# Post-LN decoder layer, tail alone: exp(k+u) by ScalarE's bias, the WKV division in halves, router logits behind the first expert product, a shorter router

**Profile.** The page is one execution under the profiler, slowest core; times in us unless marked ns, Lnnn a source line. Parts: engine busy times, 40 slices in busy tenths (PEclk is TensorE's granted clock), DMA queues, the critical chain, the costliest instruction groups (busy, mean ns, idle before and its releaser), DMA issues.

```text
span 204.0 us, 5090 instructions; the slowest of 8 cores (202.0 to 204.3 us)
## 1 busy us (share of the span) xinstructions
PE 188.9 (93%) x1940; PEld 165.4 (81%) x1940; DVE 146.1 (72%) x426; ACT 110.8 (54%) x248; POOL 87.6 (43%) x99
## 2 busy tenths in 40 slices
PE   3999999999998599999699999999998999999991
PEld 3998796897477498998578999878797999888880
DVE  0679699896899398797798378438679977982212
ACT  3174574643673458787358844377058658762220
POOL 5129999996199991106242166525540000000001
PEclk9999999879999979999979999999999999999999
DMA  7999997615784023500005100579999999600000
GB/s 170 292 321 318 332 342 238 203 34 173 195 250 172 10 100 124 194 1 3 6 3 157 55 25 3 163 200 297 309 311 363 317 337 346 218 0 2 0 0 26
DMA packets 10535, 33.73 MB, mean 165 GB/s; under 512 B 1168, under 2 KB 1808, under 8 KB 10512
## 3 DMA queue, kind: packets, MB, share of 16 engines
q1 hardware_dynamic: 10512, 33.42, 51.4%
HBM read 33.28 MB, written 0.13 MB: 164 GB/s over the span
## 4 chain that ended last, share of the span: by engine, by line
PE 48%; issue 32%; DVE 7%; DMA 6%; POOL 4%; SPq 1%; POOLq 0%
PE bank L427 12%; PE bank L569 7%; DMA slabs<-in_weights 6%; PE bank L542 4%; PE bank L550 4%; POOL wr L1213 3%; PE bank L455 3%; PE bank L436 3%; PE bank L446 2%; PE bank L557 2%; PE bank L494 2%; PE bank L463 2%; PE bank L508 1%; PE bank L504 1%; PE bank L488 1%
## 5 line engine op out<-in xcount | busy, mean ns | idle before, releaser
L427 PE MATMUL bank<-head,slabs 128*128 128x128 f32 x256 | 35.7, 300 | 0.3 <-DMA slabs<-in_weights 0.3
L427 PEld LDWEIGHTS bank<-head,slabs 128*128 128x128 f32 x256 | 34.2, 214 | 1.5 <-DMA slabs<-in_weights 0.5
L1275 PE MATMUL bank<-wr,xr 128*128 128x384 f32 (+1 forms) x144 | 31.4, 367 | 0.0
L1275 PEld LDWEIGHTS bank<-wr,xr 128*128 128x128 f32 x144 | 25.8, 188 | 2.2
L1110 POOL TENSOR_TENSOR rstd<-rstd,powers 128x1 f32<-128x1 f32 x3 | 2.3, 771 | 53.3 <-DVE rstd L1101 53.3
L792 DVE SCALAR_TENSOR_TENSOR kq<-bank,const,kq 128x127 f32<-128x127 f32 (+2 forms) x72 | 18.9, 340 | 0.0
L1429 DVE SCALAR_TENSOR_TENSOR h<-bank,cw,sg 128x96 f32<-128x96 f32 (+1 forms) x48 | 12.4, 322 | 8.8 <-ACT sg L1330 7.5
L972 POOL TENSOR_TENSOR tap_prod<-raw,const 128x508 f32<-128x508 f32 (+2 forms) x15 | 16.0, 1064 | 0.8
L792 DVE SCALAR_TENSOR_TENSOR vv<-bank,const,vv 128x127 f32<-128x127 f32 (+2 forms) x60 | 15.8, 338 | 0.6 <-ACT vv L627 0.6
L569 PE MATMUL bank<-slabs,Y 128*128 128x256 f32 x64 | 15.2, 383 | 0.0
L436 PE MATMUL bank<-slabs,head 128*128 128x512 f32 x32 | 14.7, 592 | 0.0
(11 more groups left out here) (186 smaller groups left out, 417.8 us busy)
## 6 DMA issues: line engine op xcount, KB each, us to landing
slabs<-in_weights SPq DMA_DIRECT2D x36, 512.0 KB, 6.8
slabs<-in_weights SPq DMA_DIRECT2D x12, 384.0 KB, 3.9
more_slabs<-in_weights SPq DMA_DIRECT2D x12, 384.0 KB, 10.3
more_slabs<-in_weights SPq DMA_DIRECT2D x8, 512.0 KB, 8.8
const<-in_table SPq DMA_DIRECT2D x1, 227.5 KB, 6.5
head<-in_head SPq DMA_DIRECT2D x1, 224.0 KB, 2.6
late<-in_late SPq DMA_DIRECT2D x1, 176.0 KB, 10.6
acc<-in_x SPq DMA_DIRECT2D x1, 128.0 KB, 10.3
```

What stands on the lines that cost most here:

```text
L427: last = mm(out[:, a * S:a * S + S], w[:, k, a * P:a * P + P], xT[:, k, :], start=(k == 0), stop=(k == KT - 1))
L1275: last = mm(bank[c % 2][:, 0:n], xr[x][:, k, :], w[y][:, k, :], start=(k == 0 and x == y), stop=(k == KT - 1 and x == 1))
```

**Old kernel.**

| | us |
|---|---|
| median of 3 runs | 206.35 (206.28 to 207.01) |
| the profiled execution, its own time | 206.49 |
| its span on the slowest core (core 4) | 204.3 |
| spans of the eight cores | 202.0 to 204.3 |
| TensorE busy in the span | 188.9 (93%) |
| VectorE busy | 146.1 (72%) |
| ScalarE busy | 110.8 (54%) |
| GpSimd busy | 87.6 (43%) |

**Computes.**

```python
x = _layernorm(x + attention(x))
x = _layernorm(x + wkv(time_decay, time_first, x, ctx))     # k = x, v = ctx, (8, 128, 256)
x = _layernorm(x + ffn(x))

# wkv, without the running maximum that keeps it in range: w = -exp(time_decay), u = time_first
y_t = (aa + exp(u + k_t) * v_t) / (bb + exp(u + k_t))
aa, bb = exp(w) * aa + exp(k_t) * v_t,  exp(w) * bb + exp(k_t)

# ffn: 32 experts of 96 and 16 of 128, top 4 of 32
logits = x @ gate_w.T
rw, scores = softmax(logits), sigmoid(logits)
_, sel = top_k(scores, 4)
w = take(rw, sel); w = w / w.sum(-1)
large = moe(x, Wg, Wu, Wd, scatter(sel, w))                  # silu(x Wg) * (x Wu) * weight, times Wd
small = moe(x, cWg, cWu, cWd, scatter(sel // 2, w))
out = large + 0.05 * small
```

**Patch.** exp(k+u) is made by two ScalarE activations with u as bias, where before VectorE multiplied exp(k) by exp(u) inside the two sums. GpSimd multiplies the result by v. The two sums are then one plain addition each for both halves. The reciprocal and the product behind it go half by half, and TensorE's turn of each half waits for that half only. On TensorE the logits come behind the four products of the first gate chunk that use the high part of x. In the router the copy of the logits and the subtraction of their maximum are gone (the negated maximum is the bias of the exponential), and the product with the mask and its sum are one instruction.

```diff
 # Mix
-        f(self.first[:], self.u, ACT.Exp).then_inc(self.first_set, 1)

 # tensor
-        pe.wait_ge(y_step, 1)
         for k in range(KT):
+            pe.wait_ge(y_step, k + 1)
             last = mm(dbank[:, k * P:k * P + P], num[:, k, :], ident, start=False, stop=(k == KT - 1))
...
-        pe.wait_ge(x_ev, 1)
-        pe.wait_ge(mix.loaded, 16 * mix.nload)
-        for k in range(KT):
-            last = mm(hbank[1][:, 0:NE], xT[:, k, :], gate[:, k, :], start=(k == 0), stop=(k == KT - 1))
-        last.then_inc(logit_done, 1)
         pe.wait_ge(x_hi, 1)
+
+        def logits():
+            pe.wait_ge(x_ev, 1)
+            pe.wait_ge(mix.loaded, 16 * mix.nload)
+            for k in range(KT):
+                last = mm(hbank[1][:, 0:NE], xT[:, k, :], gate[:, k, :], start=(k == 0), stop=(k == KT - 1))
+            last.then_inc(logit_done, 1)
...
                 if (kind, c) == ("gate", 0) and x == 1:
+                    logits()
                     pe.wait_ge(x_lo, 1)

 # scalar
         f(ek[:, :, 1:], by_half(kbank), ACT.Exp).then_inc(ek_done, 1)
+        for k in range(KT):
+            last = f(ekf[:, k], kbank[:, k * S:k * S + S], ACT.Exp, bias=mix.u[:, k:k + 1])
+        last.then_inc(ekf_done, 1)
...
-        act.wait_ge(route, ROUTE_EXP)
-        f(ex[:], ex[:], ACT.Exp).then_inc(ex_done, 1)
+        act.wait_ge(mx_done, 1)
+        f(ex[:], hbank[1][:, 0:NE], ACT.Exp, bias=mx[:]).then_inc(ex_done, 1)

 # vector
-        dve.wait_ge(mix.first_set, 1)
+        dve.wait_ge(ekf_done, 1)
+        v.tensor_tensor(den[:], ekf[:], by_scan(bbank)[:, :, 0:S], ALU.add).then_inc(den_step, 1)
+        dve.wait_ge(scan_done, 3)
+        dve.wait_ge(ekvf_done, 1)
+        v.tensor_tensor(num[:], ekvf[:], by_scan(abank)[:, :, 0:S], ALU.add).then_inc(num_step, 1)
+        dve.wait_ge(den_step, 1)
         for k in range(KT):
-            v.scalar_tensor_tensor(den[:, k], ek[:, k, 1:], first[:, k:k + 1], by_scan(bbank)[:, k, 0:S], ALU.mult, ALU.add
-                                   ).then_inc(den_step, 1)
-        dve.wait_ge(scan_done, 3)
-        for k in range(KT):
-            v.scalar_tensor_tensor(num[:, k], ekv[:, k, 1:], first[:, k:k + 1], by_scan(abank)[:, k, 0:S], ALU.mult, ALU.add
-                                   ).then_inc(num_step, 1)
-        dve.wait_ge(den_step, KT)
-        v.reciprocal(den[:], den[:]).then_inc(den_step, 1)
-        dve.wait_ge(den_step, KT + 1)
-        dve.wait_ge(num_step, 2)
-        v.tensor_tensor(num[:], num[:], den[:], ALU.mult).then_inc(y_step, 1)
+            v.reciprocal(den[:, k], den[:, k]).then_inc(den_step, 1)
+            dve.wait_ge(den_step, k + 2)
+            dve.wait_ge(num_step, 1)
+            v.tensor_tensor(num[:, k], num[:, k], den[:, k], ALU.mult).then_inc(y_step, 1)
...
-        v.tensor_copy(hit[:], logits)
         then(v.tensor_scalar(score[:], logits, SIGMOID_ZERO, SIGMOID_ONE, ALU.max, ALU.min))
         then(v.max(top[:], score[:]))
-        v.tensor_reduce(mx[:], hit[:], AX, ALU.max)
+        v.tensor_reduce(mx[:], logits, AX, ALU.max, negate=True).then_inc(mx_done, 1)
         then(v.max_index(idx[:], top[:], score[:]))
-        then(v.tensor_tensor(ex[:], hit[:], spread(mx[:]), ALU.subtract))
...
-        then(v.tensor_tensor(picked[:], ex[:], mask[:], ALU.mult))
-        then(v.tensor_reduce(total[:], picked[:], AX, ALU.add))
+        then(v.scalar_tensor_tensor(picked[:], ex[:], 1.0, mask[:], ALU.mult, ALU.mult, accum_out=total[:]))

 # gpsimd
         layer_norm_power(gp, rstd, powers, ln, 0)
+        pool.wait_ge(ekf_done, 1)
+        pool.wait_ge(mix.loaded, 16 * mix.nload)
+        gp.tensor_tensor(ekvf[:], ekf[:], val[:], ALU.mult).then_inc(ekvf_done, 1)
         split_lo(pool, gp, "gate", 1, 0)
```

More of the change, by code:

```diff
@@ L1061, in __init__ @@
         self.td, self.u = (const[:, at + i * KT:at + (i + 1) * KT] for i in range(2))
-        self.w, self.first = (sb(n, [P, KT]) for n in ("w", "first"))
+        self.w = sb("w", [P, KT])
         self.late = sb("late", [P, KT * S + KT * NE + NE])
@@ L1066, in __init__ @@
         self.iota = self.late[:, KT * S + KT * NE:]
-        self.loaded, self.w_step, self.clamped, self.first_set = (
-            ctx.enter_context(nc.semaphore(n)) for n in ("mix_loaded", "w_step", "u_clamped", "first_set"))
+        self.loaded, self.w_step, self.clamped = (
+            ctx.enter_context(nc.semaphore(n)) for n in ("mix_loaded", "w_step", "u_clamped"))
         self.nload = 1
@@ L1144, in mix_and_experts @@
     ident = const[:, 0:P]
-    first, val, gate, iota = mix.first, mix.val, mix.gate, mix.iota
+    val, gate, iota = mix.val, mix.gate, mix.iota
     stats, mv, rstd = sb("stats", [P, 6]), sb("mv", [P, 2]), sb("rstd", [P, 1])
     ek, ekv = (sb(n, [P, KT, R]) for n in ("ek", "ekv"))
-    num, den = (sb(n, [P, KT, S]) for n in ("num", "den"))
+    num, den, ekf, ekvf = (sb(n, [P, KT, S]) for n in ("num", "den", "ekf", "ekvf"))
     ring.grow(life)
     xT = sb("x2T", [P, KT, S])
-    score, ex, mask, hit, picked = (sb(n, [P, NE]) for n in ("score", "ex", "mask", "hit", "picked"))
+    score, ex, mask, picked = (sb(n, [P, NE]) for n in ("score", "ex", "mask", "picked"))
     hits = sb("hits", [P, TOP_K, NE])
@@ L1173, in mix_and_experts @@
     ekv_done = sem("ekv_done")
+    ekf_done = sem("ekf_done")
+    ekvf_done = sem("ekvf_done")
     scan_done = sem("wkv_scans")
@@ L1186, in mix_and_experts @@
     ex_done = sem("ex_done")
+    mx_done = sem("mx_done")
     sg_done = sem("sg_done")
@@ L1399, in vector @@
         logits = hbank[1][:, 0:NE]
-        v.tensor_copy(hit[:], logits)
         then(v.tensor_scalar(score[:], logits, SIGMOID_ZERO, SIGMOID_ONE, ALU.max, ALU.min))
         then(v.max(top[:], score[:]))
-        v.tensor_reduce(mx[:], hit[:], AX, ALU.max)
+        v.tensor_reduce(mx[:], logits, AX, ALU.max, negate=True).then_inc(mx_done, 1)
         then(v.max_index(idx[:], top[:], score[:]))
-        then(v.tensor_tensor(ex[:], hit[:], spread(mx[:]), ALU.subtract))
-        assert count[0] == ROUTE_EXP
         dve.wait_ge(mix.loaded, 16 * mix.nload)
@@ L1456, in mix_and_experts @@
     return sync, tensor, scalar, vector, gpsimd
-ROUTE_EXP = 4
-ROUTE_LARGE = ROUTE_EXP + 7
+ROUTE_LARGE = 9
 ROUTE_END = ROUTE_LARGE + 2
```

**Estimate beforehand.** The prediction took two serial stretches, division with turn and router, as bounded by things the diff leaves, such as TensorE's constant products and the table load. It summed -0.35 + 0.25 = -0.1 us to 206.2 us, range 205.4 to 206.9.

**Effect.** Slower: a run takes 0.58% more time than it did.

| | before | changed |
|---|---|---|
| median, us (13 runs each, same sessions) | 207.16 | 208.26 |
| ratio to before, with its 95% interval | | 1.0058 (1.003 to 1.0086) |
| the profiled execution, us | 206.49 | 208.0 |
| its span on the slowest core, us | 204.3 (core 4) | 206.0 (core 6) |
| spans of the eight cores, us | 202.0 to 204.3 | 200.4 to 206.0 |

A forecast was written before the change was run, and what follows sets the result against it.

The forecast's parts named there:

- the division's stretch: Division and turn of y: only the second half's passes stay behind the last product, so the second layer norm starts 0.35 us earlier.
- TensorE's constant products: In the division: they fill TensorE until 144.00 us, so the turn of y starts at most about 0.16 us sooner.
- the logits' place: In the router: logits behind four expert products come 0.74 us later; exponential 0.4 to 0.5 us nearer; h about 0.25 us later.
- the table load: In the router: 1.28 us, behind the exponential and ahead of silu; VectorE's own shorter router stays hidden behind it.
- The way to the other side: In the division: GpSimd's extra product holds up VectorE's sum, nothing gained there, the router's loss stays, about 206.7 us.

**Why the prediction was wrong.**

The forecast was 206.2 us, no change to be measured; the kernel became slower by 0.58% (interval 0.3 to 0.86%). Distances below are counted from a mark, the start of TensorE's product that puts x in its bank just ahead of the division. From there to the last instruction it is 66.00 us before and 67.56 us after.

**The main cause.** The first half of VectorE's product of numerator and reciprocal, both operands in SBUF, met a GpSimd subtraction on SBUF and took 1.85 us in place of 0.29 us; everything behind it in VectorE's order waited. With the divisor moved to PSUM in the changed kernel and nothing else altered, it took 0.29 us inside the same subtraction, and what lies behind the mark fell from 67.56 to 66.13 us. With the subtraction moved away and the operands left in SBUF it took 0.29 us too. The Trainium skill's page "SBUF — State Buffer" has the rule: a VectorE instruction with two SBUF inputs contends with a GpSimd instruction that reads SBUF ("Who interferes with whom"), and the one that starts first gets the shared pair of ports for the whole instruction ("SBUF: two separate sides"). For GpSimd's subtraction the traces agree: 1.85 us with it, 0.29 us without. They do not for every GpSimd instruction: a like product took 0.29 us inside a GpSimd power of 1.05 us (rows at the end).

**That the division's stretch would end 0.35 us earlier.** This is the step that failed: 1.22 us later. The split of the reciprocal and product was priced at fixed overhead alone, from VectorE's rows, and GpSimd's row beside them was not laid over the new start times. In the kernel before GpSimd's subtraction ran from 141.88 to 143.68 us and the product began at 143.67 us; an edit that moved the product forward or the subtraction back by more than some 0.1 us would make them meet. The change did both: the product started 4.27 us behind the mark in place of 5.44, and the subtraction ended at 5.97 us in place of 5.46. Without the collision the sum of this step was near: with the divisor in PSUM the stretch came out 0.32 us shorter than before.

**That TensorE's constant products keep the turn of y from starting more than 0.16 us sooner.** Not binding in the changed kernel, where the turn waited 0.40 us for the first half and 0.70 us for the second. With the divisor in PSUM TensorE did go from its constant products into the turn with no wait shown, but the turn started 5.61 us behind the mark against 5.93 before, 0.32 us sooner and not 0.16: the bound was read from recorded ends, and there the turn's record starts 0.16 us ahead of the recorded end of the constant products. That 0.35 and 0.32 us lie so near is in part luck.

**That the logits' place costs 0.74 us and the exponential comes 0.4 to 0.5 us nearer, net 0.25 us.** Right: from the second layer norm's statistics to the turn of the second chunk's h it is 11.97 us, 0.27 us more than before. With the logits put back ahead of the expert products and the rest of the change kept it was 11.28 us, so their place costs 0.69 us and the shorter router gives 0.42 us.

**That the table load hides the shorter router.** Right. It is still 1.28 us ahead of silu, and h of the first chunk still waits for silu.

**The way to the other side.** GpSimd's additional product was to hold up VectorE's sum, 206.7 us. It did not: it was done at 140.68 us, and the sum started at 141.41 us. What it held up was GpSimd's own subtractions behind it: the last of them ended 0.51 us later than before, counted from the mark. With the product whole and the rest of the change kept, the second layer norm's statistics came 0.40 us later than before; this later subtraction and the earlier product share in that. With the halves alone on the kernel before, and no additional product, they came 0.71 us later.

**A gain that the prediction put at nothing.** Dropping ScalarE's exp(u) ahead of the mark was not in the sum. In the first layer norm GpSimd's power of one element took 0.57 us in place of 0.94, and the stretch from the statistics there to the mark 2.40 us in place of 2.77, on every core. The kernel that has the halves alone and keeps exp(u) has 2.77 us. That exp(u) is the cause is argued and not shown: no run put it back alone.

**The size.** The division lost 1.22 us and the router 0.27 us: 1.49 us of the 1.56 us behind the mark, and the remaining 0.07 us are about what reading spans to 0.1 us allows. Less the 0.37 us gained ahead of the mark the loss is 1.19 us, against 1.2 us by the ratio (0.0058 x 207), in an interval of 0.6 to 1.8 us. The totals of single kernels scatter too much to rank variants that are 0.5 us apart: the mark's own start varies by 5.5 us between cores of one execution of the changed kernel, whose mean granted clocks are 0.961 to 0.987.

**What to carry to other kernels.**

When VectorE work is moved or cut up, lay the running GpSimd instructions over its new start times, and mark each VectorE instruction with both inputs in SBUF (and each cast from SBUF to SBUF). One that landed inside a GpSimd subtraction here paid the rest of that subtraction, however short it was itself (0.29 us became 1.85 us); an operand in PSUM, or GpSimd work in another place, avoided it. GpSimd's powers of 1 and 4 elements per partition did not hold up VectorE (rows below). And where two edits travel together, price each by the wait that ends last: here the later logits ate what the shorter router gave.

**What the runs showed of the hardware.**

By the records, the blocked instruction does its work from slightly ahead of the recorded end of the blocker. Take the end of the VectorE record less its undisturbed length, against GpSimd's recorded end:

| kernel | GpSimd's end, us | VectorE's end less its own length, us | difference |
|---|---|---|---|
| changed | 144.41 | 144.56 - 0.29 = 144.27 | -0.14 |
| before, halves alone | 145.08 | 145.23 - 0.29 = 144.94 | -0.14 |
| changed, GpSimd's subtraction for up 1 moved behind its power (a VectorE cast) | 151.82 | 151.85 - 0.17 = 151.68 | -0.14 |
| changed, product whole | 142.05 | 142.33 - 0.43 = 141.90 | -0.15 |

So the wait is inside the record, which therefore shows as busy time, with no releaser: the profile's idle column does not tell of it. A record far above the mean of its form is the sign.

It also goes the other way, in the kernel before already. VectorE's subtraction of two SBUF tensors starts first, and GpSimd's power of one element takes 0.82 us; at the end of the kernel, alone, it takes 0.55 us. Timelines of core 4, near 146 and near 200 us:

```profile
145.67 0.56 DVE L1213 TENSOR_TENSOR wr<-slabs,wr 128x384 fp32r<-128x384 f32 x1
145.82 0.82 POOL L1110 TENSOR_TENSOR rstd<-rstd,powers 128x1 f32<-128x1 f32 x1 [2.13 <-DVE rstd L1101]
```

```profile
200.60 0.55 POOL L1110 TENSOR_TENSOR rstd<-rstd,powers 128x1 f32<-128x1 f32 x1 [50.39 <-DVE rstd L1101]
```

The layer norm waits for that power, so the subtraction put there to fill the wait seems to lengthen it by 0.27 us. The first layer norm bears it out: where VectorE's subtraction started 0.05 us ahead of the power, the power took 0.94 us, and in the changed kernel, where it started 0.09 us behind, 0.57 us.

That same row shows a limit: VectorE's subtraction of two SBUF tensors lay inside the power and took its usual 0.56 us. The attention part of the kernel before has both cases for one form, a product of `xg` with itself, inside GpSimd's power of 4 elements per partition and inside its product of 512 elements (core 4):

```profile
91.85 1.05 POOL L1031 TENSOR_TENSOR rms<-ms,powers 128x4 f32<-128x4 f32 x1
92.12 0.29 DVE L922 SCALAR_TENSOR_TENSOR prod<-xg 128x128 f32<-128x128 f32 x1
...
125.26 1.04 POOL L349 TENSOR_TENSOR xg<-xg,rms 128x512 f32<-128x512 f32 x1
125.33 1.12 DVE L922 SCALAR_TENSOR_TENSOR prod<-xg 128x128 f32<-128x128 f32 x1
```

Inside the power it took 0.29 us, inside the product 1.12 us. Whether it is the few elements or the power that leaves VectorE free, these rows do not tell.

And a cast of 8 elements per partition, with one input, was blocked like the product, in the kernel with GpSimd's subtraction moved: 1.29 us in place of 0.17 us. The same page of the Trainium skill, "SBUF — State Buffer" ("Who interferes with whom"), counts copies and casts among the operations that can take the shared port in their two-port modes; the 1.29 us agree with it.
